# Attention scores computed in both orientations in place of transposed probabilities, with row sums taken by one-hot matmuls

### What does this kernel compute?

```python
def attention(x):                          # _lora_proj(x, W, A, B) = x W' + 2 x A' B'
    q, k, v = ...                          # 16, 4 and 4 heads, rope on q and k
    k, v = repeat(k, 4), repeat(v, 4)
    attn = softmax(einsum('bhqd,bhkd->bhqk', q, k) / 8)
    return _lora_proj(einsum('bhqk,bhkd->bhqd', attn, v), Wo, oA, oB)
x = x + layernorm(attention(layernorm(x)))
x = x + layernorm(experts(layernorm(x)))
```

### What does the change do?

The work is cut into 16 periods for each sequence: a period is one pair of heads and two of its four key tiles. Queries and keys now hold two heads of a pair in the two halves of 64 rows, and each 64-row matmul of one head stands beside that of the other head, in another PSUM bank. For each period:

- `scores` computes plain scores (high parts alone, 2 x 2 matmuls), five periods ahead, for the row maximum only; VectorE reduces two heads in one instruction. Every four periods four transposes (`turn_max`) bring the maxima into rows.
- `scores_t` computes the scores again, transposed (keys on the partitions, 512 queries): 2 x 8 matmuls of 64 rows x 512 columns, of which the last pair subtracts the maximum through a selection matrix. ScalarE exponentiates 1024 columns at once, without bias or sum.
- `attend` takes these probabilities as they are. The transposes of the probabilities and their copies are gone.
- `row_sums` multiplies the same probabilities with a one-hot matrix, four matmuls of 256 columns for each key tile, in four column groups of 32.

Plain and transposed scores use the same four PSUM banks (`ps_pair`). The high part of the attention output is made on ScalarE and not on VectorE, q is stacked by one instruction on each engine and not by two, the loop over the sequences is written out, and a constant made by GpSimd is loaded instead.

```diff
-        def exp(b, u):
-            nc.scalar.activation(probs[:, u % 4, :], bank_of(u)[:], ACT.Exp,
-                                 bias=neg_max[:, u % 4:u % 4 + 1],
-                                 accum_out=sums[b.parity][:, qt, head:head + 1]).then_inc(exped, 1)
-        def copy_turned(b, u):
...
+        def exp(s):
+            act.wait_ge(st_done, s + 1)
+            t = s // 2
+            if s % 2 == 0 and t >= 2:
+                act.wait_ge(sums_done, t - 1)
+            nc.scalar.activation(probs[:, s % 4, :, :], ps_pair[s % 2][:], ACT.Exp).then_inc(exp_done, 1)
...
+            nc.vector.reduce_max(neg_max[:, group % 2, qt, pair % GP:P:HD], ps_pair[i][:], AX_X, negate=True).then_inc(max_done, 1)
...
-        def turn_probs(b, u):
-            for k in range(4):
-                last = turn(ps_turned[u % 2][:, k * P:(k + 1) * P], probs[:, u % 4, k * P:(k + 1) * P], ident[:])
...
+        def scores(u, ahead=True):
+            if ahead:
+                pe.wait_ge(exp_done, u - 2 * AHEAD + 1)
+            for j in range(2):
+                rows = slice(j * HD, j * HD + HD)
+                last = mm(ps_pair[i][:, j, :], q[rows, qt * P:(qt + 1) * P], k[rows, pair // GP, 0, :], start=True, stop=True)
+            last.then_inc(s_done, 1)
+        def scores_t(s):
+            if t - 1 + AHEAD < ALL:
+                pe.wait_ge(max_done, 2 * (t - 1 + AHEAD) + i + 1)
+            for j, rows in enumerate(halves):
+                mm(ps_pair[i][:, j, :], k[rows, 0, :], q_hi[rows, :], start=True, stop=False)
+            for j, rows in enumerate(halves):
+                mm(ps_pair[i][:, j, :], k[rows, 0, :], q_lo[rows, :], start=False, stop=False)
+            for j, rows in enumerate(halves):
+                mm(ps_pair[i][:, j, :], k[rows, 1, :], q_hi[rows, :], start=False, stop=False)
+            for j, rows in enumerate(halves):
+                last = mm(ps_pair[i][:, j, :], sel_max[rows, pair % GP, :], max_rows[rows, :], start=False, stop=True)
+            last.then_inc(st_done, 1)
+        def attend(t):
+            for s in (2 * t, 2 * t + 1):
+                for j in range(2):
+                    last = mm(ps_out[HD * j:HD * j + HD, :], v_sb[b % 2][:, kt, kv * HD:(kv + 1) * HD], probs[:, s % 4, j, :],
+                              start=(kt == 0), stop=(kt == TT - 1))
+        def row_sums(t):
+            for s in (2 * t, 2 * t + 1):
+                for j in range(2):
+                    for half in range(2):
+                        g = 32 * (2 * j + half)
+                        last = mm(ps_sum[g:g + 32, 0:S // 2], one_hot[:, r // 2, :], probs[:, s % 4, j, half * (S // 2):(half + 1) * (S // 2)],
+                                  start=(r == 0 and s % 2 == 0), stop=(r == PERIODS - 1 and s % 2 == 1))
...
+        def slot(b):
+            for r in range(PERIODS):
+                t = b * PERIODS + r
+                scores_t(2 * t)
+                scores_t(2 * t + 1)
+                beside(b, r, 1)
+                if t + AHEAD < ALL:
+                    scores(2 * (t + AHEAD))
+                    scores(2 * (t + AHEAD) + 1)
+                if t > 0:
+                    attend(t - 1)
+                    row_sums(t - 1)
+                beside(b, r, 2)
```

More of the change, by code:

```diff
@@ L84, in layer_program @@
     assert D == P and S == 512 and NB % 2 == 0 and NB >= 4 and CHUNKS % RING == 0
+    assert (2 * (NB - 1)) % 3 == 0 and PERIODS == 16
     def sb(name, shape, dt=F32):
@@ L98, in next_tensor @@
         return (nc.sbuf_base + 31) // 32 * 32
[L100 to L104, removed]
+    at_k0 = next_tensor()
+    k_pair = [sb("k_pair0", [P, NKV, 2, S], F32R)]
+    q_block = [None, None, None]
+    q_block[2] = sb("q_block2", [P, 2, 4, S], F32R)
+    q_block[0] = sb("q_block0", [P, 2, 4, S], F32R)
+    at_block1 = next_tensor()
+    q_block[1] = sb("q_block1", [P, 2, 4, S], F32R)
+    k_pair.append(sb("k_pair1", [P, NKV, 2, S], F32R))
+    at_probs = next_tensor()
+    probs = sb("probs", [P, 4, 2, S])
     at_wqkv = next_tensor()
@@ L127, in layer_program @@
     ident = sb("ident", [P, P])
[L128 to L133, removed]
+    sel = sb("sel", [P, PAIRS, 2, P], F32R)
+    sel_max = sb("sel_max", [P, GP, P], F32R)
+    one_hot = sb("one_hot", [P, PAIRS, 32])
+    low_rows = sb("low_rows", [P, 1])
+    neg_max = sb("neg_max", [P, 2, TT, P])
+    max_rows = sb("max_rows", [P, S], F32R)
+    inv_sum = sb("inv_sum", [P, S // 2])
+    inv_hi = sb("inv_hi", [P, S // 2], F32R)
+    inv_split = sb("inv_split", [P, S // 2], F32R)
     y_t = sb("y_t", [P, S])
+    x1 = y_t[:].rearrange("p (t d) -> p t d", t=TT)
     x_again = sb("x_again", [P, TT, D])
-    x1 = sb("x1", [P, TT, D])
     stats = sb("stats", [P, 4, TT, 6])
@@ L204, in layer_program @@
     small = sb("small", [P, 5, TT])
[L207 to L216, removed]
+    w_raw, b_raw, wo_raw = over(
+        at_probs,
+        ("w_raw", [P, OCH, P], F32),
+        ("b_raw", [P, OCH + 1, RANK], F32),
+        ("wo_raw", [P, PAIRS * P], F32))
+    w_fold, sel_raw, sel_max_raw = over(
+        at_k0 + 16384,
+        ("w_fold", [P, 3, 512], F32),
+        ("sel_raw", [P, PAIRS, 2, P], F32),
+        ("sel_max_raw", [P, GP, P], F32))
+    o_flat = o_t[0:RANK, :, :].rearrange("p a b -> p (a b)")
+    lora_b = o_flat[:, 0:(OCH + 1) * P].rearrange("p (o d) -> p o d", o=OCH + 1)
+    lora_a = o_flat[:, 1792:1792 + 3 * P].rearrange("p (o d) -> p o d", o=3)
+    oa_raw = o_flat[:, 2304:2304 + 1024]
     wo_fold = o_t[:, 0:2, :]
-    ps_scores = [psum(f"ps_scores{i}") for i in range(3)]
-    ps_turned = [psum(f"ps_turned{i}") for i in range(2)]
+    ps_pair = [ctx.enter_context(nc.psum_tensor(f"ps_pair{i}", [P, 2, 512], F32)) for i in range(2)]
     ps_out = psum("ps_out")
@@ L224, in layer_program @@
     ps_post = psum("ps_post")
-    ps_hidden = ps_scores[0:2]
-    ps_weight = [ps_scores[2]] + ps_turned
+    ps_sum = psum("ps_sum")
+    half_bank = [ps_pair[i // 2][:, i % 2, :] for i in range(4)]
+    ps_hidden = half_bank[0:2]
+    ps_weight = half_bank[2:4] + [ps_sum[:]]
     ps_y = [ps_out, ps_post]
@@ L238, in layer_program @@
     ready_pool = sem("ready_pool")
[L240 to L245, removed]
+    st_done = sem("st_done")
+    exp_done = sem("exp_done")
+    s_done = sem("s_done")
+    max_done = sem("max_done")
+    max_turned = sem("max_turned")
+    max_ready = sem("max_ready")
+    pv_done = sem("pv_done")
+    sums_done = sem("sums_done")
     o_copied = sem("o_copied")
@@ L308, in layer_program, with step @@
     out_stored = sem("out_stored")
[L311 to L326, removed]
-    def tile_and_columns(n):
-        return n // 3, (2, 0, 1)[n % 3]
-    jobs = [("proj", 0)]
+    def step(s):
+        t = s // 2 % PERIODS
+        return t // 2, 2 * (t % 2) + s % 2
@@ L335, in layer_program @@
+    TURN_MAX = (3, 7, 11, 15)
+    first_jobs = [("x", 0), ("proj", 0)]
     for n in range(PROJ):
         if n + 1 < PROJ:
[L337 to L357, removed]
-    def prep_bank(c, job):
-        if c.reg is None and c.const == 0:
-            return ps_scores[job[1] % 3] if job[0] == "proj" else ps_turned[job[1] % 2]
-        return ps_prep
+            first_jobs.append(("proj", n + 1))
+        first_jobs.append(("turn", n))
+    later_jobs = [PREP[at] for at in sorted(PREP)]
@@ new lines, in layer_program, with prepared, prep_at @@
+    assert sorted(later_jobs) == sorted(first_jobs)
+    PREP_PE = len(later_jobs)
+    def prepared(c, job):
+        return c * PREP_PE + (later_jobs if c else first_jobs).index(job) + 1
+    def prep_at(b, r, side):
+        return PREP.get((r, side)) if 0 <= r and b + 1 < NB else None
+    def prep_bank(c, job):
+        if c == 0 and job[0] == "proj":
+            return half_bank[job[1] % 3]
+        if c == 0 and job[0] == "turn":
+            return (half_bank[3], ps_sum[:])[job[1] % 2]
+        return ps_prep[:]
@@ L366, in spread_bank, with spread_at @@
+    X_STATS, X_NORM = 14, 15
+    INV_HI = 1
+    SPREAD = 2
+    O_SPLIT = 5
+    O_PROJ = 6
+    Y_COPY, Y_STAT, Y_NORMED = 14, 14, 15
+    def spread_at(r, side):
+        pair = 2 * (r - SPREAD) + side - 1
+        return pair if 0 <= pair < PAIRS else None
     def spread_bank(pair, alone):
-        return ps_scores[pair % 3] if alone else ps_post
+        return half_bank[pair % 4] if alone else ps_post[:]
     def lora_of(o):
@@ L483, in _ @@
         load_x(Batch(1))
-        slots(sp, slot)
+        for b in range(NB):
+            slot(Batch(b), left=NB - 1 - b, first=b == 0)
         load_x_again(Batch(NB - 1))
@@ L517, in out_low @@
         def out_low(a, pair):
[L518 to L521, removed]
+            n = a * PAIRS + pair
+            pool.wait_ge(o_high, n + 1)
+            if n >= 2:
+                pool.wait_ge(projected, n - 1)
+            nc.gpsimd.tensor_tensor(o_lo[:, n % 2, :], o_t[:, n % O_RING, :], o_hi[:, n % 3, :].bitcast(F32),
                                     ALU.subtract).then_inc(o_low, 1)
@@ L546, in slot @@
```

(253 more changed lines are left out.)

551 lines of the change are left out of this document (242 added, 309 removed).

### What did one profiled run look like?

The page is one execution under the profiler, slowest core; times in us unless marked ns, Lnnn a source line. Parts: engine busy times, 40 slices in busy tenths (PEclk is TensorE's granted clock), DMA queues, the critical chain, the costliest instruction groups (busy, mean ns, idle before and its releaser), DMA issues.

```text
span 2685.1 us, 50444 instructions
## 1 busy us (share of the span) xinstructions
PE 2538.3 (95%) x14782; PEld 1774.5 (66%) x14782; DVE 1961.7 (73%) x3810; ACT 2069.4 (77%) x4491; POOL 911.2 (34%) x969
## 2 busy tenths in 40 slices
PE   7899999999999999999999999999998888888887
PEld 5666666666666666666666666666656667666666
DVE  4778777777878777777878777777766667676765
ACT  2797888979788887979788887979756666666666
POOL 1113132221313122121313222131236666666666
PEclk9899999999999999999999999999989999999999
DMA  1000000000000000000000000001000000000000
GB/s 37 5 1 13 9 5 9 5 10 5 9 10 9 9 5 10 5 9 6 13 9 5 10 5 9 9 1 44 17 9 13 17 19 23 12 23 16 20 20 20
DMA packets 58841, 32.81 MB, mean 12 GB/s; under 512 B 3830, under 2 KB 57892, under 8 KB 58588
## 3 DMA queue, kind: packets, MB, share of 16 engines
q1 hardware_dynamic: 56796, 28.38, 3.8%
q10 hardware_dynamic: 1792, 1.36, 0.2%
HBM read 21.34 MB, written 8.39 MB: 11 GB/s over the span
## 4 chain that ended last, share of the span: by engine, by line
PE 71%; issue 11%; DVE 7%; ACT 5%; POOL 3%; DVEq 2%; POOLq 0%; ACTq 0%; DMA 0%; SPq 0%
PE ps_turned L1172 17%; PE ps_out L1183 16%; PE ps_scores L1165 7%; PE ps_scores L1164 7%; POOL gated_lo L528 2%; DVE neg_max L840 2%; PE ps_prep L1147 2%; PE ps_post L1204 2%; PE ps_post L1210 2%; ACT probs L612 2%; PE ps_prep L1142 1%; PE ps_prep L1141 1%; PE ps_prep L1143 1%; PE ps_post L1211 1%; PE ps_post L1212 1%
## 5 line engine op out<-in xcount | busy, mean ns | idle before, releaser
L840 DVE TENSOR_REDUCE neg_max<-ps_scores 128x1 f32<-128x512 f32 x1008 | 689.2, 688 | 319.4 <-PE ps_scores L1165 309.1
L612 ACT ACTIVATE probs<-ps_scores,neg_max 128x512 f32<-128x512 f32 x1008 | 696.3, 691 | 183.6 <-DVE neg_max L840 161.6
L622 ACT ACTIVATE probs_t<-ps_turned 128x512 f32<-128x512 f32 x1024 | 611.7, 597 | 66.2 <-PE ps_turned L1172 64.5
L1172 PE MATMUL ps_turned<-ident,probs 128*128 128x128 f32 x4096 | 644.0, 280 | 11.8 <-issue 6.4
L1172 PEld LDWEIGHTS ps_turned<-ident,probs 128*128 128x128 f32 x4096 | 464.8, 141 | 237.8 <-issue 149.3
L1183 PE MATMUL ps_out<-probs_t,v_sb 128*64 128x256 f32 x4096 | 556.3, 392 | 0.2
L528 POOL TENSOR_TENSOR gated_lo<-gated,gated_hi 128x512 fp32r<-128x512 f32 x320 | 419.5, 1321 | 216.9 <-ACT gated_hi L663 200.9
L1164 PE MATMUL ps_scores<-k_stack,q_stack 128*128 128x512 f32 x1008 | 480.8, 477 | 2.1 <-DVE q_stack L822 2.1
L1183 PEld LDWEIGHTS ps_out<-probs_t,v_sb 128*64 128x64 f32 x4096 | 249.0, 136 | 259.8 <-issue 157.9
L514 POOL TENSOR_TENSOR rope_c<-rope_c,rope_s 128x256 f32<-128x256 f32 (+1 forms) x192 | 127.7, 665 | 828.0 <-DVE rope_s L809 828.0
L1165 PE MATMUL ps_scores<-k_stack,q_stack 128*128 128x512 f32 x1008 | 398.3, 395 | 0.0
(11 more groups left out here) (185 smaller groups left out, 3989.5 us busy)
## 6 DMA issues: line engine op xcount, KB each, us to landing
x_in<-in_L_attn_x_dram SPq DMA_DIRECT2D x16, 256.0 KB, 3.1
x_again<-in_L_attn_x_dram SPq DMA_DIRECT2D x16, 256.0 KB, 3.2
x_after_attention<-x SPq DMA_DIRECT2D x16, 256.0 KB, 2.3
x_in<-x_after_attention SPq DMA_DIRECT2D x16, 256.0 KB, 2.9
xe_again<-x_after_attention SPq DMA_DIRECT2D x16, 256.0 KB, 3.1
out_dram<-out_sb SPq DMA_DIRECT2D x16, 256.0 KB, 2.3
probs_t<-in_L_attn_Wq_dram ACTq DMA_DIRECT2D x1, 512.0 KB
probs_t<-in_L_attn_Wo_dram ACTq DMA_DIRECT2D x1, 512.0 KB, 8.0
```

Source lines behind the costliest of these rows:

```text
L612: nc.scalar.activation(probs[:, u % 4, :], bank_of(u)[:], ACT.Exp, bias=neg_max[:, u % 4:u % 4 + 1], accum_out=sums[b.parity][:, qt, head: ...
L622: nc.scalar.activation(probs_t[g % 2][:, u % 2, :, qo:qo + P], ps_turned[u % 2][:].rearrange("p (k q) -> p k q", k=4), ACT.Copy).then_inc( ...
L840: nc.vector.reduce_max(neg_max[:, u % 4:u % 4 + 1], bank_of(u)[:], AX_X, negate=True).then_inc(maxed, 1)
L1172: last = turn(ps_turned[u % 2][:, k * P:(k + 1) * P], probs[:, u % 4, k * P:(k + 1) * P], ident[:])
```

### What were the times without the change?

| | |
|---|---|
| time, median of 3 runs | 2677.6 us (2676.1 to 2686.8) |
| span of the profiled execution | 2685.1 us |
| TensorE matmul busy | 2538.3 us (95%) |
| ScalarE busy | 2069.4 us (77%) |
| VectorE busy | 1961.7 us (73%) |
| GpSimd busy | 911.2 us (34%) |
| chain that ended last, by engine | PE 71%, issue 11%, DVE 7%, ACT 5%, POOL 3% |

### What happened to the run time?

New time over old: 1.033, so slower.

The kernel after the change took 2768.6 us (2766.8 to 2772.9) against 2681.5 us for the one before (four runs of each): a ratio of 1.033 (95% interval 1.031 to 1.035), slower by 87 us. That lies inside the stated range of 2480 to 2790 us, but on the other side of the kernel before: the prediction said faster.

What follows compares the result with a forecast made beforehand. TensorE was taken to bound the attention stage: 5.6 + 0.3 + 1.5 = 7.4 us a period, less overlap 7.2 us, 0.2 us below before. Over 256 periods that saves 55 us: 2620 us, range 2480 to 2790 us.

Steps and rivals of the forecast that it cites:

- That TensorE is the bound: Attention stage: TensorE's matmuls start back to back, 7.42 us for a sixteenth of a sequence; work saved on ScalarE is off the path.
- That the 64-row halves run at once: Transposed scores: both halves together take 1.9 us in a period; one after the other, 2.4 us more, about 3200 us, one in ten.
- The row sums: New TensorE work in each period: four column groups at once, about 1.0 us.
- the v product: TensorE's v product on 512 columns: about 1.9 us in a period.
- The wait for the exps: Plain scores wait in PSUM for both exps of the period: about 0.3 us, with a 1024-column exp estimated at 1.1 us.
- The changes between matmul forms: TensorE's changes from one matmul form to another: 0.2 us in a period, raising 5.4 us to 5.6 us.
- side work: TensorE's work for the neighbouring sequences: 1.5 us in a sixteenth of a sequence, which stays.
- the prediction's prices of the groups: TensorE's transposed and plain scores, v product, row sums and turned maxima in a period: 5.4 us together.
- Less what overlaps: Last step of the period's sum: 7.4 us less overlap, taken as 7.2 us.
- The strongest rival: Exp waits and form changes cost 0.7 us more than counted: 7.9 us in a period, 2800 us; slower overall 0.36.

### Why was the prediction wrong?

The prediction said that TensorE bounds the attention stage, that a sixteenth of a sequence (a period of the new kernel) would fall from 7.4 to 7.2 us, and that the kernel would take 2620 us. It took 2768.6 us against 2681.5 us, with 7.8 us in a period. TensorE was the bound, as the prediction said; its sum of the period failed. It put the wait for the stacked keys at nothing (0.2 us), took 0.2 us off for overlap without a row, and priced the changes between matmul forms 0.2 us too low.

**The main cause.** TensorE's new work is about as large as the work that went, and two waits that the new order brings, for the stacking of the keys (48.6 us of the run) and for the exps (53.3 us), make the sum positive. By the steps from start to start, 28 us of TensorE's time for each sequence went (24.5 us of transposed probabilities, 0.4 us of inverse sums, 3.2 us of the v product, of which 0.5 us were pauses of the loop and the rest came with wider columns). In their place came 16.0 us of row sums, 12.0 us of scores (36.7 + 13.8 against 38.5 us) and 2.5 us for the maxima, with 2.6 us more around the neighbouring sequences: 33 us. About 6.4 us of that is waiting, 101.9 us over 16 sequences by two runs. With the transposes of the keys placed later the kernel took 2719.9 us, 48.6 us less; with the exp that the plain scores wait for halved on top, 2666.7 us, 53.3 us less again and 0.5% below the kernel before. So with both waits removed, the second by leaving work out, the rebuilt kernel is worth some 14 us, and with them it costs 87 us.

**That TensorE is the bound** held. With the row sums of every second period left out, the time fell by 120.6 us, 0.94 us for each of them against the 1.00 us that they take; and ScalarE's busy time fell by 746 us while the kernel became slower.

**That the 64-row halves run at once** held. A pair takes 0.23 us from start to start, as one 128-row matmul did. The Trainium skill, "TensorEngine Tiling (Array Packing)", section Overview, gives up to 2x for a dimension of 64 or less; the trace agrees.

**The row sums (1.0 us in a period) and the v product (1.9 us)** were sized right: 1.00 and 1.87 us.

**The wait for the exps (0.3 us in a period)** was named and nearly right: halving that exp gave back 0.21 us in each of 256 periods. An exp of 1024 columns took 1.02 us where the prediction estimated 1.1 us.

**The changes between matmul forms (0.2 us in a period; a form is the rows and columns of the array that a matmul takes)** were the term that was mis-sized. Putting two more of them into each period, between the v product and the row sums, cost 76.7 us, 0.15 us for each change. The changed kernel has about six in a period (transposed scores, side work, plain scores, v product, row sums, side work and back), which would make 0.9 us; that the others cost as much as these two is an estimate. The steps give nearly that. Without changes, eight pairs of transposed scores and two of plain ones at 0.23 us make 2.3 us; the v product makes 1.72 us (four more of its eight records take 0.86 us: 1.87 us for eight less 1.01 us for four), the row sums in the same way 0.86 us, and the maxima 0.1 us: 5.0 us. With both waits removed the steps of these groups add up to 92.4 us for a sequence, 5.8 us in a period. So the changes took some 0.8 us, of which the prediction's prices of the groups (5.4 us) held 0.4 us and its own term 0.2 us. The kernel before has by count about five changes in a sixteenth, so their number is not what made the difference between the two kernels; it is what the sum of parts missed. The Trainium skill, same page, section Key Properties, says that changing the tiling mode drains TensorE; the 0.15 us of this case fit that, though no run shows the draining itself.

**The wait for the stacked keys** was not in the sum at all: 54 us of idle time ahead of the projections and the maxima, 0.2 us in a period. Four copies on ScalarE (1.53 us) and four subtractions on VectorE (1.72 us) stand between a key transpose and the next work in its PSUM bank, and the new table left three of the four transposes of a sequence only the 2.1 us of transposed scores for them.

**"Less what overlaps"** was the step without a row behind it: the parts added up to 7.4 us, and the prediction took 7.2 us. No run shows such an overlap: with both waits removed a period took 7.4 us (118.1 us for a sequence), where the parts without the exps' wait had been 5.6 + 1.5 = 7.1 us. The 0.2 us were 51 us of the forecast; the sum as worked out would have said no gain. Changes of form (0.2 us), stacked keys (0.2 us), side work (0.1 us) and this deduction (0.2 us) less the 0.1 us by which the exp wait came out shorter make the 0.6 us from 7.2 to the measured 7.8 us. Another 10.8 us came from the start of the stage, where ten plain scores and their maxima go ahead.

**The strongest rival that the prediction named**, 7.9 us in a period and 2800 us, came close, in part by luck. It laid 0.7 us on the waits for the exps and the changes of form together; the second gave 0.2 us and the first came out shorter, while 0.4 us came from the stacked keys and the deduction, which it did not name.

**What stays open.** The wait for the exps was not removed with all the work in place. Moving the plain scores behind the v product took their wait away but made the kernel 44 us slower, since the maximum then starts later and the stacking of keys and queries stands behind it in VectorE's order: idle time ahead of the projections rose from 38.9 to 104.8 us. Whether an order exists that has neither wait was not tried.

### What carries over to other kernels?

Where one engine is the bound, add up its work from start to start on both sides of the change, and do not subtract a gain from overlap that no row shows; here freeing 746 us on ScalarE did not make the kernel faster. Count the changes of the array's form and price them, here at 0.15 us each, before packing small matmuls beside large ones. When a buffer is shared by two uses in turn, look for what the bound engine waits for at each handover, and at what stands ahead of that work in the other engine's queue: placing the key transposes later was worth 48.6 us, and placing the plain scores later made it 44 us worse.

### What did the runs show of the hardware?

Waiting of a few tenths of a microsecond hardly shows as idle time of the matmuls: these last 0.39 us or more by the profile and start 0.23 us apart, so a start that is late by less than the difference leaves no gap. In the changed kernel the matmul groups put only 4.7 us down to the wait of the plain scores for an exp, the weight loads 60.1 us (TensorE's matmuls, then its weight loads):

```profile
PE ps_pair L1207 <- ACT probs L619: 4.7, 15, 0.4
```

```profile
PEld ps_pair L1207 <- ACT probs L619: 60.1, 137, 0.7
```

Neither is the price. With the key transposes placed later the matmuls show 10.0 us of this wait and the loads 76.0 us; halving the exp gave back 53.3 us, with 33.2 us left on the loads. The steps from start to start came nearest: those of the plain scores fell by 3.7 us for each sequence, 59 us in 16.

```profile
PE ps_pair L1206 <- ACT probs L618: 10.0, 32, 0.4
```
